# Three rounded parts in both expert stages, and a transformer front without a loop in which ScalarE swaps the rope halves

## The chip, the cores and the metric

One core of one Trainium2 chip runs the whole program. The metric is the device time of one execution in microseconds (us); lower is better. The kernel before took 4793.55 us (median of three runs, 4791.98 to 4799.23).

## The reference, cut to what matters

The program is a stack of four gated blocks, each a cross-attention stage (x0 to x3) and a feed-forward stage (f0 to f3), over 16 batches of 56 rows of 256 numbers. The change touches two feed-forward stages:

- **f1**, a transformer layer with experts. `h = layernorm(x)`; `a = rmsnorm(h)`; queries (32 heads of 128), keys and values (4 heads) are projected from `a`, rotated by their position (rope), causal attention is taken, `x2 = h + attention @ wo`; `b = rmsnorm(x2)`; a sigmoid router picks 8 of 32 experts for each row. Then

```
y = x2 + shared(b) + sum over e of weight[row, e] * expert_e(b)
expert(b) = (silu(b @ Wg) * (b @ Wu)) @ Wd        # 256 -> 128 -> 256
x = x + tanh(gate) * y
```

- **f3**, a token mixture: the same with 8 experts and a shared one, without attention and without the residual; here a row's weight multiplies the gate half as well, ahead of silu.

Rope on a head vector of two halves (lo, hi): `lo' = lo*cos - hi*sin`, `hi' = hi*cos + lo*sin`.

## The kernel before, in words

The rows stay in SBUF as eight tiles of 128 (two batches of 64 slots, 56 of them used). Engines wait for one another on counted semaphores only, and each engine's instruction order is written by hand. A `Banks` object hands PSUM banks round: PE's `take` waits until the bank's last user has released it (`copied`), the reader's `get` waits until PE has filled it.

**The front of f1** is `transformer_front` (L2332). `front_plan(TILES)` writes one list of steps; every engine walks that same list and issues its own part of each step. The letters: P norms a tile (layernorm, then rmsnorm), PT turns the normed rows into columns, V projects the values, R one of nine rope groups of a tile (group 0 the four key heads, 1 to 8 four query heads each; 8 PE matmuls), S the scores of 8 pairs of heads, N the normalising of the softmax, T the transposing of probabilities, O attention times values, A the output projection, H0 to H3 what follows attention (residual sum and second norm, columns, router logits, routing weights). The first tile's nine groups stand alone ahead of S (the prologue, in which P of tile 1 lies too); after that the V and R of tile u+1 are laid between the S and T steps of tile u. S of a tile waits until all nine of its groups are turned (`pe.wait_ge(s["rope"], GROUPS * (u + 1))`). TILES is 4, and a loop (`nc.Fori(0, PAIRS // TILES)`, L2406) runs the list twice, so there are two prologues and two ends.

A rope group goes through three engines: ACT copies the 128x512 bank out of PSUM (`raw`, L2616) and so releases it; DVE multiplies by cos (`turn`, L2513) and the upper 64 partitions by sin into the lower half (L2515), POOL the lower 64 by sin into the upper half (L2670), and DVE adds (L2522). The causal mask (`mask_scores`) is a DVE multiplication with a 0/1 table and a second DVE operation, L2534, that adds a table.

**The experts** of f1 (prefix f1b) and of f3 (f3b) are one function, `experts` (L2777). For each expert and each half of the 896 rows (448 columns: a job), PE makes the gate and the up product (`up`, L2860, two matmuls each), ACT takes silu (`a_part`, L2907), DVE multiplies the up product by the row's weight (`b_part`, L2891), POOL multiplies the two (`act`, L2918), and PE adds the down product into four PSUM banks that are kept over all experts (`down`, L2868, two matmuls). In f3, DVE first multiplies the gate product by the weight (L2886). All matmuls are fp32, and `down` of a job is issued behind `up` of the next. The work is cut into blocks, at whose ends all engines meet and semaphores are cleared (L95): one that loads, one for the shared expert, and one per round of 8 experts (4 in f3), the rounds in a loop. SP loads an expert's three arrays (`wgu`, `wd`, and `weight`, a row broadcast to 128 partitions) into a slot once the slot's last `down` is done.

## Time and profile before

| | us |
|---|---|
| median of three runs | 4793.55 (4791.98, 4793.55, 4799.23) |
| the profiled execution: its time, its span | 4788.1, 4786.3 |
| front of f1, from its first layernorm to the experts' first load | 1078.8 to 1664.1: 585.3 |
| experts of f1 | 1664.1 to 2008.0: 343.9 |
| experts of f3, to the end | 4674.0 to 4786.3: 112.3 |
| busy over the span: PE, DVE, ACT, POOL | 4039.2, 2614.7, 2007.9, 1614.0 |

The granted TensorE clock was 0.922 of full over the whole span. "Busy" counts the time in which an instruction runs; a row of the timeline gives an instruction's start, its duration, its engine, its line, and in brackets how long the engine had been idle and what it waited for.

### The profile page before, as it was taken

The numbers are of one execution on the slowest core, as the hardware profiler recorded it, in microseconds if no ns is written. First come the engines' busy times: TensorE is split into PE (matmuls) and PEld (weight loads), VectorE is DVE, ScalarE is ACT, GpSimd is POOL, SyncE is SP. The second block draws the span as 40 slices with busy tenths as digits, with TensorE's granted clock in tenths as the row PEclk, the third lists the DMA queues.
The fourth block names the chain that finished last, engine by engine and source line by source line (L and its number), as shares of the span: only waits on it lengthen the run. The fifth ranks groups of instructions, "written<-read, shape, count | busy, mean of one in ns | idle before, by whom it ended". The sixth has DMA issues, their size and how long they took to land. (4 is left out here: it accounts for less than half of the span.)

```text
span 4786.3 us, 79212 instructions
## 1 busy us (share of the span) xinstructions
PE 4039.2 (84%) x30154; PEld 3351.4 (70%) x30154; DVE 2614.7 (55%) x5937; ACT 2007.9 (42%) x3334; POOL 1614.0 (34%) x1130
## 2 busy tenths in 40 slices
PE   6999359996868799779988876689999999999977
PEld 5777248885756644367777764379999999999963
DVE  5787554446757511256676654545555555555542
ACT  5788223332212211146666552334444444445421
POOL 3333013332212122111111100655566556556521
PEclk9999669997989899879999998889999999999988
DMA  4333025530000033021111111601011011001002
GB/s 126 107 105 92 26 88 170 161 87 1 1 1 1 25 102 91 27 71 44 49 46 38 52 49 32 157 27 31 27 31 32 23 31 36 23 27 31 27 1 70
DMA packets 168188, 259.26 MB, mean 54 GB/s; under 512 B 75916, under 2 KB 141644, under 8 KB 159036
## 3 DMA queue, kind: packets, MB, share of 16 engines
q1 hardware_dynamic: 167820, 254.25, 17.8%
q8 instruction: 243, 3.98, 0.3%
q14 instruction: 125, 1.02, 0.1%
HBM read 236.25 MB, written 17.98 MB: 53 GB/s over the span
## 5 line engine op out<-in xcount | busy, mean ns | idle before, releaser
L692 DVE CUSTOM_DVE_ANT_0 xh_soft<-xh_s,xh_mask 128x500 f32<-128x500 f32 x768 | 487.1, 675 | 114.9 <-PE xh_s L604 109.0
L614 PE MATMUL xh_t<-tables,xh_soft 128*125 128x128 f32 x3072 | 421.2, 290 | 23.1 <-ACT xh_probsT L856 14.7
L614 PEld LDWEIGHTS xh_t<-tables,xh_soft 128*125 128x125 f32 x3072 | 379.9, 196 | 81.6 <-issue 42.2
L876 POOL TENSOR_TENSOR xh_ctx_low<-xh_ctxT,xh_ctx_high 128x1000 fp32r<-128x1000 f32 x96 | 223.8, 2349 | 560.9 <-ACT xh_ctx_high L836 557.2
L856 ACT ACTIVATE xh_probsT<-xh_t 125x512 f32<-125x512 f32 x640 | 340.2, 598 | 172.4 <-PE xh_t L614 171.9
L849 ACT ACTIVATE xh_soft<-xh_soft,xh_neg_max 128x1500 f32<-128x1500 f32 x256 | 393.2, 1542 | 23.9 <-DVE xh_neg_max L700 23.9
L1343 DVE CUSTOM_DVE_ANT_0 xg_soft<-xg_s,xgw_mask 128x500 f32<-128x500 f32 x384 | 246.5, 677 | 284.2 <-PE xg_s L1253 283.4
L1442 POOL TENSOR_TENSOR xg_soft<-xg_soft,xg_recip 128x1500 f32<-128x1500 f32 x128 | 344.0, 2687 | 10.0
L1397 ACT ACTIVATE xg_soft<-xg_soft,xg_neg_max 128x1500 f32<-128x1500 f32 x128 | 198.1, 1548 | 333.1 <-DVE xg_neg_max L1347 333.1
L1277 PE MATMUL xg_o<-xg_probsT,xg_values 125*128 125x224 f32 x1536 | 303.0, 354 | 6.2 <-ACT xg_probsT L1404 5.2
L1277 PEld LDWEIGHTS xg_o<-xg_probsT,xg_values 125*128 125x128 f32 x1536 | 287.2, 191 | 7.2 <-ACT xg_probsT L1404 5.6
L1218 PE MATMUL xg_s<-xgw_wk_high,xgw_ctx_high 128*125 128x256 f32 x768 | 227.5, 296 | 47.3 <-POOL xgw_ctx_low L1424 25.6
L1327 DVE SCALAR_TENSOR_TENSOR xg_keys_low<-xg_s,column_vectors,xg_keys_high 128x500 fp32r<-128x500 f32 x192 | 133.2, 734 | 224.7 <-ACT xg_keys_high L1383 224.4
L2860 PE MATMUL f1b_s<-f_tokT,f1b_wgu 128*128 128x448 f32 x528 | 214.7, 552 | 28.8 <-PEq L95 28.8
L2017 POOL TENSOR_SCALAR x_k_exp<-x_k_exp 125x512 f32<-125x512 f32 x96 | 142.8, 1489 | 244.1 <-ACT x_k_exp L1987 244.0
L1230 PE MATMUL xg_s<-xgw_wv_high,xgw_ctx_high 128*125 128x256 f32 x768 | 221.4, 288 | 1.8 <-DVE xg_keys_low L1327 0.3
L1218 PE MATMUL xg_s<-xgw_wk_low,xgw_ctx_high 128*125 128x256 f32 x768 | 219.1, 285 | 0.0
L1218 PE MATMUL xg_s<-xgw_wk_high,xgw_ctx_low 128*125 128x256 f32 x768 | 218.9, 285 | 0.0
L1230 PE MATMUL xg_s<-xgw_wv_high,xgw_ctx_low 128*125 128x256 f32 x768 | 216.1, 281 | 0.0
L1230 PE MATMUL xg_s<-xgw_wv_low,xgw_ctx_high 128*125 128x256 f32 x768 | 215.6, 281 | 0.0
L635 PE MATMUL xh_o<-xh_probsT,xh_values 125*32 125x112 f32 x6144 | 183.9, 268 | 15.1 <-issue 10.3
L2860 PEld LDWEIGHTS f1b_s<-f_tokT,f1b_wgu 128*128 128x128 f32 x528 | 102.4, 195 | 131.6 <-issue 131.6
(483 smaller groups left out, 10508.8 us busy)
## 6 DMA issues: line engine op xcount, KB each, us to landing
xh_ctxT<-ctxT SPq DMA_DIRECT2D x32, 1500.0 KB, 7.4
xh_values<-ctx SPq DMA_DIRECT2D x16, 1500.0 KB
x_ctxT<-ctxT SPq DMA_DIRECT2D x16, 1500.0 KB, 22.3
x_ctx_rows<-ctx SPq DMA_DIRECT2D x16, 1500.0 KB
xgw_raw<-ctxT SPq DMA_DIRECT2D x48, 500.0 KB, 4.0
f1b_weight<-f_weights SPq DMA_DIRECT2D x32, 448.0 KB, 4.5
xh_mask<-mask_BxSxS_ff SPq DMA_DIRECT2D x32, 328.1 KB
f1b_wgu<-f_wgu SPq DMA_DIRECT2D x33, 256.0 KB, 2.7
```

Source lines behind the costliest of these rows:

```text
L614: mm = pe.transpose(bank[0:KC, i * 128:(i + 1) * 128], soft[m % 8][:, n * KC:(n + 1) * KC], ident)
L692: v.tensor_tensor_reduce(soft[m % 8][:, j * THIRD:(j + 1) * THIRD], bank[:, 0:THIRD], add, 1.0, -3.0e38, ALU.add, ALU.max, tops[g % 2][:, ...
L849: a.activation(soft[m % 8][:, :], soft[m % 8][:, :], ACT.Exp, bias=neg_max[:, m % RING:m % RING + 1], accum_out=sums[:, m % RING:m % RING ...
L856: a.activation(probsT[m % 4][:, 4 * q:4 * q + 4, :], bank[0:KC, :].rearrange("p (i n) -> p i n", i=4), ACT.Copy).then_inc(copied, 1)
L876: g.tensor_tensor(ctx_low[b % copies][:, :, cols], ctxT[:, :, cols], whole(ctx_high[b % copies][:, :, cols]), ALU.subtract).then_inc(s["lo ...
L1218: mm = pe.matmul(bank[0:KC, d * 256:(d + 1) * 256], lhsT, rhs, start=(k == 0), stop=(k == len(pairs) - 1))
L1230: mm = pe.matmul(bank[0:KC, d * 256:(d + 1) * 256], lhsT, rhs, start=(k == 0), stop=(k == len(pairs) - 1))
L1277: mm = pe.matmul(out, values[:, k, group * 128:(group + 1) * 128], moving, start=(k == 0), stop=(k == NKC - 1))
L1343: v.tensor_tensor_reduce(soft[m % 3][:, cols], bank[:, 0:THIRD], mask[:, cols], 1.0, -3.0e38, ALU.add, ALU.max, tops[m % 2][:, j:j + 1]).t ...
L1397: a.activation(soft[m % 3][:, :], soft[m % 3][:, :], ACT.Exp, bias=neg_max[:, r:r + 1], accum_out=sums[:, r:r + 1]).then_inc(s["exp_done"], 1)
L1442: g.tensor_tensor(soft[m % 3][:, :], soft[m % 3][:, :], recip[:, r:r + 1].to_broadcast([128, SK]), ALU.mult).then_inc(s["p_ready"], 1)
L2860: mm = pe.matmul(bank[:, 0:HALF], wgu[i][:, k, m * 128:(m + 1) * 128], columns(k, h), start=(k == 0), stop=(k == 1))
```

## The change

**Front.** TILES is 8, so that the loop runs once. ACT copies the two 64-partition halves of a rope bank swapped into SBUF (two 64x512 copies); DVE multiplies the bank itself by cos, the swapped copy by a sin table whose sign has been exchanged (128x512), and adds; DVE releases the bank, after the cos product; POOL has no part in a group. The mask becomes one operation (times a scalar, plus a table of additive terms), so L2534 goes. The steps P and H0 are split (P, P2, P3, P4; H0, H2, H3), their pieces stand between rope groups or T steps, the router's two steps are now called H4 and H5, and P of tile u+2 begins behind T 1 of tile u, one piece a step.

**Experts.** One block holds all 33 (9) experts. Every fp32 operand is split into two rounded ones (fp32r): ACT copies the high part, DVE subtracts to get the low part, and each product becomes three matmuls, high by high, high by low, low by high (`split_parts`). SP loads into a ring of six slots that are free once the parts are made; `down` lags `up` by two jobs.

```diff
-    NH, KV, HD, TILES = 32, 4, 128, 4
+    NH, KV, HD, TILES = 32, 4, 128, 8
...
-        late = [(h, u - 1, 0) for h in ("H0", "H1", "H2", "H3")] if u else []
+        late = {n: [(op, u - 1, 0)] for n, op in ((0, "H2"), (1, "H3"), (2, "H1"), (4, "H4"), (7, "H5"))} if u else {}
+        early = dict(zip(range(5), [[op] for op in norm(u + 2)] + [[("PT", u + 2, 0)]])) if u + 2 < tiles else {}
```

DVE's part of a rope group (`turn`):

```diff
-                        sb.copied(v, ("rope", u, i))
+                        bank, copied = sb.get(v, ("rope", u, i))
+                        v.wait_ge(s["swapped"], 2 * r + 2)
...
-                        v.tensor_tensor(turned[0:64, :, :, :].rearrange("p h b q -> p (h b) q"), src[64:128, :, :, :].rearrange(
-                            "p h b q -> p (h b) q"), again(sin[64:128, :], 8), ALU.mult).then_inc(s["turned_v"], 1)
+                        v.tensor_tensor(by_cos[:, :, :, :].rearrange("p h b q -> p (h b) q"), bank[:, :].rearrange(
+                            "p (a q) -> p a q", a=8), again(cos, 8), ALU.mult).then_inc(s["cos_done"], 1)
+                        v.tensor_tensor(by_sin[:, :, :, :].rearrange("p h b q -> p (h b) q"), src[:, :, :, :].rearrange(
+                            "p h b q -> p (h b) q"), again(sin, 8), ALU.mult).then_inc(s["turned"], 1)
                         v.wait_ge(s["cos_done"], r + 1)
+                        v.sem_inc(copied, 1)
```

ACT's part:

```diff
-                            a.activation(raw[n % 2 ^ u % 2][:, :, :, :].rearrange("p h b q -> p (h b q)"), bank[:, :],
-                                         ACT.Copy).then_inc(copied, 1)
+                            for to, at in ((slice(0, 64), slice(64, 128)), (slice(64, 128), slice(0, 64))):
+                                a.activation(swapped[r % 2][to, :, :, :].rearrange("p h b q -> p (h b q)"), bank[at, :],
+                                             ACT.Copy).then_inc(s["swapped"], 1)
```

POOL's, which goes:

```diff
-                            g.tensor_tensor(by_sin[j][64:128, :, :, :].rearrange("p h b q -> p (h b) q"),
-                                            raw[j][0:64, :, :, :].rearrange("p h b q -> p (h b) q"),
-                                            again(sin[0:64, :], 8), ALU.mult).then_inc(s["turned_p"], 1)
```

In `experts`, PE's three products and the order of its jobs:

```diff
+    RING, LAG = 6, 2
...
+                        pairs = [pair for k in range(2) for pair in split_parts(
+                            wgu_high[x % 3][:, k, cols], wgu_low[x % 3][:, k, cols], tok_high[:, k, half], tok_low[:, k, half])]
...
+                for n in range(len(jobs) + LAG):
+                    if n < len(jobs):
+                        up(n)
+                    if n >= LAG:
+                        down(n - LAG)
```

DVE's job:

```diff
+                    if x < count:
+                        (wd_parts if h else wgu_parts)(x + 1)
+                    if n:
+                        act_parts(n - 1)
...
+                    if scale_gate and x:
+                        bank, done = sb.get(v, ("a", n))
+                        v.tensor_tensor(a_part[n % 2][:, :], bank[:, 0:HALF], weight[x % RING][:, part], ALU.mult).then_inc(done, 1)
+                    bank, done = sb.get(v, ("b", n))
```

ACT's job (the same two lines for the parts, then silu):

```diff
+                    if x < count:
+                        (wd_parts if h else wgu_parts)(x + 1)
+                    if n:
+                        act_parts(n - 1)
...
+                        a.activation(a_part[n % 2][:, :], bank[:, 0:HALF], ACT.Silu).then_inc(done, 1)
```

Three places show how the instructions stand. First DVE in the front's prologue, where tile 0's rope groups surround the norm of tile 1; before:

```order
L2522 TENSOR_TENSOR f1a_queriesT<-f1a_by_cos,f1a_by_sin 128x4x2x64
L208 COPY f1a_x<-x_all 128x256
L210 BN_STATS f1a_stats<-f1a_x 128x6
L212 BN_AGGR f1a_mv<-f1a_stats 128x2
L214 TENSOR_SCALAR f1a_var<-f1a_mv 128x1
L220 TENSOR_SCALAR f1a_xn<-f1a_x,f1a_mv,f1a_rstd 128x256
L2562 COPY f1a_normed<-f1a_xn 128x256
L2498 TENSOR_SCALAR f1a_ms<-f1a_ms 128x1
L2503 TENSOR_SCALAR f1a_h_row<-f1a_xn,f1a_h_rstd 128x256
L2513 TENSOR_TENSOR f1a_by_cos<-f1a_raw,tables 128x512
L2515 TENSOR_TENSOR f1a_by_sin<-f1a_raw,tables 64x512
```

and now:

```order
L2526 TENSOR_TENSOR f1a_queriesT<-f1a_by_cos,f1a_by_sin 128x4x2x64
L208 COPY f1a_x<-x_all 128x256
L210 BN_STATS f1a_stats<-f1a_x 128x6
L212 BN_AGGR f1a_mv<-f1a_stats 128x2
L214 TENSOR_SCALAR f1a_var<-f1a_mv 128x1
L2517 TENSOR_TENSOR f1a_by_cos<-f1a_s,tables 128x512
L2519 TENSOR_TENSOR f1a_by_sin<-f1a_swapped,tables 128x512
L2526 TENSOR_TENSOR f1a_queriesT<-f1a_by_cos,f1a_by_sin 128x4x2x64
L220 TENSOR_SCALAR f1a_xn<-f1a_x,f1a_mv,f1a_rstd 128x256
L2568 COPY f1a_normed<-f1a_xn 128x256
L2517 TENSOR_TENSOR f1a_by_cos<-f1a_s,tables 128x512
```

The norm's steps, which stood in one piece, now have a rope group between them; the cos product reads the bank (f1a_s) and the sin product has 128 partitions.

Second, POOL at the front's start, before:

```order
L231 TENSOR_TENSOR f1a_rstd<-f1a_var,minus_half 128x1
L2663 TENSOR_TENSOR f1a_h_rstd<-f1a_ms,minus_half 128x1
L2670 TENSOR_TENSOR f1a_by_sin<-f1a_raw,tables 64x512 x5
L231 TENSOR_TENSOR f1a_rstd<-f1a_var,minus_half 128x1
L2663 TENSOR_TENSOR f1a_h_rstd<-f1a_ms,minus_half 128x1
L2670 TENSOR_TENSOR f1a_by_sin<-f1a_raw,tables 64x512 x8
```

and now:

```order
L231 TENSOR_TENSOR f1a_rstd<-f1a_var,minus_half 128x1
L2675 TENSOR_TENSOR f1a_h_rstd<-f1a_ms,minus_half 128x1
L231 TENSOR_TENSOR f1a_rstd<-f1a_var,minus_half 128x1
L2675 TENSOR_TENSOR f1a_h_rstd<-f1a_ms,minus_half 128x1
L231 TENSOR_TENSOR f1a_rstd<-f1a_var,minus_half 128x1
L2675 TENSOR_TENSOR f1a_h_rstd<-f1a_ms,minus_half 128x1 x2
```

All 64x512 products have left POOL; one-column powers remain.

Third, DVE in the experts of f1, before (from the zeroing of yT):

```order
L2931 MEMSET f1b_yT 128x2048
L2921 UNCONDITIONAL_BRANCH
L2878 UNCONDITIONAL_BRANCH
L2893 COPY f1b_b_part<-f1b_s 128x448 x2
L2843 UNCONDITIONAL_BRANCH
L2937 UNCONDITIONAL_BRANCH
L2878 UNCONDITIONAL_BRANCH
L2891 TENSOR_TENSOR f1b_b_part<-f1b_s,f1b_weight 128x448 x16
```

and now, two jobs and a bit of the steady state:

```order
L2916 TENSOR_TENSOR f1b_b_part<-f1b_s,f1b_weight 128x448
L2889 TENSOR_TENSOR f1b_wd_low<-f1b_wd,f1b_wd_high 128x256
L2893 TENSOR_TENSOR f1b_act_low<-f1b_act,f1b_act_high 128x448
L2916 TENSOR_TENSOR f1b_b_part<-f1b_s,f1b_weight 128x448
L2884 TENSOR_TENSOR f1b_wgu_low<-f1b_wgu,f1b_wgu_high 128x512
L2893 TENSOR_TENSOR f1b_act_low<-f1b_act,f1b_act_high 128x448
L2916 TENSOR_TENSOR f1b_b_part<-f1b_s,f1b_weight 128x448
L2889 TENSOR_TENSOR f1b_wd_low<-f1b_wd,f1b_wd_high 128x256
```

Between two `b_part` there now stand the low part of the next expert's weights and the low part of the job before.

## Rows read from the trace of the kernel before

**Rows 1.** The page's first part: busy us, share of the span, instructions.

```profile
PE 4039.2 (84%) x30154; PEld 3351.4 (70%) x30154; DVE 2614.7 (55%) x5937; ACT 2007.9 (42%) x3334; POOL 1614.0 (34%) x1130
```

**Rows 2.** Windows, front: us, busy PE PEld DVE ACT POOL, clock, DMA share, GB/s.

```profile
1078.80:1123.70 44.90, 20.84 (x153) 18.09 (x153) 31.80 (x43) 7.91 (x18) 16.55 (x13) 0.73 0.00 1
1123.70:1180.80 57.10, 45.84 (x262) 37.34 (x262) 43.63 (x63) 17.30 (x34) 15.59 (x11) 0.81 0.00 1
1180.80:1243.70 62.90, 52.92 (x333) 43.83 (x333) 47.73 (x80) 18.23 (x40) 14.46 (x12) 0.95 0.01 1
1243.70:1304.00 60.30, 53.97 (x331) 45.51 (x331) 45.38 (x72) 17.98 (x36) 14.04 (x10) 0.92 0.00 1
1304.00:1371.00 67.00, 54.41 (x254) 43.37 (x254) 22.74 (x62) 14.17 (x32) 1.10 (x2) 0.86 0.00 1
1371.00:1418.90 47.90, 21.95 (x152) 18.93 (x152) 31.37 (x43) 7.90 (x18) 17.64 (x13) 0.71 0.01 2
```

**Rows 3.** Timeline of PE: the first S of three tiles, and V behind one.

```profile
1180.82 1.99 PE L2451 MATMUL f1a_s<-f1a_keysT,f1a_queriesT 128*128 128x56 f32 x16 [1.36 <-DVE f1a_queriesT L2522]
...
1243.71 3.66 PE L2451 MATMUL f1a_s<-f1a_keysT,f1a_queriesT 128*128 128x56 f32 x16 [6.42 <-DVE f1a_queriesT L2522]
1247.17 3.74 PE L2434 MATMUL f1a_s<-f1w_wv,f1a_in_T 128*128 128x512 f32 x4
1254.40 1.89 PE L2451 MATMUL f1a_s<-f1a_keysT,f1a_queriesT 128*128 128x56 f32 x16
...
1304.04 3.66 PE L2451 MATMUL f1a_s<-f1a_keysT,f1a_queriesT 128*128 128x56 f32 x16 [5.65 <-DVE f1a_queriesT L2522]
```

**Rows 4.** Timeline, end of the first prologue: rope operations with POOL beside them, and without.

```profile
1118.72 1.26 POOL L2670 TENSOR_TENSOR f1a_by_sin<-f1a_raw,tables 64x512 f32<-64x512 f32 x1 [2.15 <-ACT f1a_raw L2616]
1118.73 1.80 DVE L2515 TENSOR_TENSOR f1a_by_sin<-f1a_raw,tables 64x512 f32<-64x512 f32 x1
...
1121.41 0.69 DVE L2513 TENSOR_TENSOR f1a_by_cos<-f1a_raw,tables 128x512 f32<-128x512 f32 x1
1122.14 0.69 DVE L2515 TENSOR_TENSOR f1a_by_sin<-f1a_raw,tables 64x512 f32<-64x512 f32 x1
```

**Rows 5.** Groups by line: busy us, mean ns, idle: the mask's second operation.

```profile
L2534 DVE TENSOR_TENSOR f1a_soft<-f1a_soft,tables 128x448 f32<-128x448 f32 x32 | 20.0, 625 | 1.1
```

**Rows 6.** Windows, experts of f1 and f3: start and steady work (columns as rows 2).

```profile
1664.10:1679.80 15.70, 0.00 (x0) 0.03 (x1) 1.76 (x1) 0.03 (x1) 0.00 (x0) 0.50 0.88 298
1679.80:1998.60 318.80, 306.09 (x792) 152.08 (x792) 41.20 (x66) 37.11 (x67) 74.44 (x66) 0.98 0.23 72
...
4674.00:4683.00 9.00, 0.00 (x0) 0.00 (x0) 1.76 (x1) 0.00 (x0) 0.00 (x0) 0.50 0.75 226
4683.00:4776.00 93.00, 87.03 (x216) 42.31 (x216) 21.22 (x34) 12.14 (x21) 20.32 (x18) 0.95 0.17 56
```

**Rows 7.** Timeline of one job of f1's experts.

```profile
1704.14 0.62 DVE L2891 TENSOR_TENSOR f1b_b_part<-f1b_s,f1b_weight 128x448 f32<-128x448 f32 x1 [3.89 <-PE f1b_s L2860]
...
1704.90 1.13 POOL L2918 TENSOR_TENSOR f1b_act<-f1b_a_part,f1b_b_part 128x448 f32<-128x448 f32 x1 [3.37 <-DVE f1b_b_part L2891]
...
1707.15 0.54 ACT L2907 ACTIVATE f1b_a_part<-f1b_s 128x448 f32<-128x448 f32 x1 [3.97 <-PE f1b_s L2860]
...
1708.65 0.62 DVE L2891 TENSOR_TENSOR f1b_b_part<-f1b_s,f1b_weight 128x448 f32<-128x448 f32 x1 [3.88 <-PE f1b_s L2860]
```

**Rows 8.** Timeline of PE in x2: rounded (fp32r) parts, 500 columns each.

```profile
2150.55 0.38 PE L550 MATMUL xh_s<-xh_ctx_high,xh_wkvT_high 128*128 128x500 f32 x1
2150.77 0.39 PE L550 MATMUL xh_s<-xh_ctx_low,xh_wkvT_high 128*128 128x500 f32 x1
```

**Rows 9.** Groups by line, x1: DVE's making of a low part (x in 1000 columns).

```profile
L1938 DVE TENSOR_TENSOR x_low<-x_ctxT,x_high 128x1000 fp32r<-128x1000 f32 x48 | 57.3, 1195 | 32.5 <-ACT x_high L1966 32.5
```

**Rows 10.** The page's DMA issues: an expert's first array, us from issue to landing.

```profile
f1b_wgu<-f_wgu SPq DMA_DIRECT2D x33, 256.0 KB, 2.7
```

**Rows 11.** Window of 100 us in x2 (columns as rows 2).

```profile
2050.00:2150.00 100.00, 86.22 (x691) 70.05 (x692) 64.18 (x156) 49.05 (x74) 17.46 (x10) 0.83 0.16 54
```

More of the change, by code:

```diff
@@ L2315, in front_plan @@
         some = AHEAD[u > 0][4]
-        plan += late[:1] + ahead[:some] + [("N", u, 3)]
-        ahead, late = ahead[some:], late[1:]
+        plan += [("H0", u - 1, 0)] * (u > 0) + ahead[:some] + [("N", u, 3)]
+        ahead = ahead[some:]
         for n in range(8):
@@ new lines, in experts, with arrived, token_columns @@
+        order = [count] + list(range(count))
+        jobs = [(x, h) for x in range(count + 1) for h in range(2)]
+        for n in range(len(jobs)):
+            sb.number(("a", n), ("b", n))
+        sb.number(*[("y", i) for i in range(PAIRS)])
+        def arrived(eng, x):
+            eng.wait_ge(s[f"weights_in{x % RING}"], 16 * sum(2 if e == 0 else 3 for e in range(x % RING, x + 1, RING)))
+        def token_columns(k):
+            return tokT[:, k, :, :, :].rearrange("p t b q -> p (t b q)")
@@ L2944, in _, with up @@
             @block.tensor
             def _(pe):
+                def up(n):
+                    x, h = jobs[n]
+                    pe.wait_ge(s["wgu_low"], x + 1)
+                    half = slice(h * HALF, (h + 1) * HALF)
+                    for m, key in enumerate((("a", n), ("b", n))):
+                        bank, filled = sb.take(pe, key)
+                        cols = slice(m * 128, (m + 1) * 128)
+                        pairs = [pair for k in range(2) for pair in split_parts(
+                            wgu_high[x % 3][:, k, cols], wgu_low[x % 3][:, k, cols], tok_high[:, k, half], tok_low[:, k, half])]
+                        for k, (lhsT, rhs) in enumerate(pairs):
+                            mm = pe.matmul(bank[:, 0:HALF], lhsT, rhs, start=(k == 0), stop=(k == len(pairs) - 1))
+                        mm.then_inc(filled, 1)
@@ new lines, in down @@
+                def down(n):
+                    x, h = jobs[n]
+                    pe.wait_ge(s["wd_low"], x + 1)
+                    pe.wait_ge(s["act_low"], n + 1)
+                    for o in range(2):
+                        cols = slice(o * 128, (o + 1) * 128)
+                        pairs = split_parts(wd_high[x % 3][:, cols], wd_low[x % 3][:, cols], act_high[n % 2][:, :], act_low[n % 2][:, :])
+                        for k, (lhsT, rhs) in enumerate(pairs):
+                            mm = pe.matmul(sums[o][h][:, 0:HALF], lhsT, rhs, start=(x == 0 and k == 0),
+                                           stop=(residual is None and x == count and k == 2), skip_group_check=True)
+                    mm.then_inc(s["down_done"], 1)
@@ new lines, in _ @@
+                for k in range(2):
+                    a.activation(tok_high[:, k, :], token_columns(k), ACT.Copy).then_inc(s["tok_high"], 1)
+                wgu_parts(0)
+                wd_parts(0)
+                for n, (x, h) in enumerate(jobs):
+                    if x < count:
+                        (wd_parts if h else wgu_parts)(x + 1)
+                    if n:
+                        act_parts(n - 1)
+                    if scale_gate and x:
+                        sb.copied(a, ("a", n))
+                        a.activation(a_part[n % 2][:, :], a_part[n % 2][:, :], ACT.Silu).then_inc(s["silu_done"], 1)
+                    else:
+                        bank, done = sb.get(a, ("a", n))
+                        if n >= 2:
+                            a.wait_ge(s["act_ready"], n - 1)
+                        a.activation(a_part[n % 2][:, :], bank[:, 0:HALF], ACT.Silu).then_inc(done, 1)
+                        sb.copied(a, ("a", n))
+                        a.sem_inc(s["silu_done"], 1)
@@ L2970, in _ @@
                                      sums[o][h][:, 0:HALF].rearrange("p (t q) -> p t q", q=SQ), ACT.Copy).then_inc(s["drained"], 1)
-            @block.vector
-            def _(v):
-                for i in range(PAIRS):
-                    bank, done = sb.get(v, ("y", i))
-                    v.scalar_tensor_tensor(out=core.x[:, i, :], in0=bank[:, 0:D], scalar=core.gates[:, gate:gate + 1],
-                                           in1=core.x[:, i, :], op0=ALU.mult, op1=ALU.add).then_inc(done, 1)
+            @block.gpsimd
+            def _(g):
+                for n, (x, h) in enumerate(jobs):
+                    g.wait_ge(s["silu_done"], n + 1)
+                    sb.copied(g, ("b", n))
+                    if n >= 2:
+                        g.wait_ge(s["act_low"], n - 1)
+                    g.tensor_tensor(act[n % 2][:, :], a_part[n % 2][:, :], b_part[n % 2][:, :], ALU.mult).then_inc(s["act_ready"], 1)
         st.reset()
-        st.reset(st.kept)
 def transformer_moe(nc, core, w, gate, ahead):
@@ L2986, in transformer_moe @@
         transformer_front(nc, core, w, residual, tokT, ahead)
-        experts(nc, core, "f1b", gate, tokT, residual, w["f1_wgu"], w["f1_wd"], w["f1_weights"], 32, False, 8)
+        experts(nc, core, "f1b", gate, tokT, residual, w["f1_wgu"], w["f1_wd"], w["f1_weights"], 32, False)
 def token_moe(nc, core, w, gate):
```

309 lines of the change are left out of this document (127 added, 182 removed).

## Prediction

> **What bounds the kernel now.** I read four views: the page's totals, windows cut by stage, PE's timeline at the seams of a stage, and the groups by line for prices. The totals say that PE is busy for 84% of the span and DVE for 55% [rows 1], so a gain must come out of PE's work or PE's waits; they do not say in which stage. The windows cut the front of f1 at the first S of each tile [rows 2]. There the second and later tiles take 62.9 and 60.3 us with PE busy for 53 to 54 of them, the prologue takes 44.9 us with PE busy for 20.8 and DVE for 31.8, and the second round of the loop pays a whole prologue again, 47.9. So DVE bounds the prologues, and PE bounds the tiles apart from a wait at each seam. PE's timeline shows that wait: the first S stands 6.42 us for DVE's last rope group [rows 3]. Its 16 matmuls then take 3.66 us instead of the 1.89 of the next S, and V behind it 3.74: PE works at half its clock after the long wait, while after the 1.36 us wait of the tile before S took 1.99 [rows 3]. In the experts PE is busy for 306 of 318.8 us at a granted clock of 0.98, the other engines for 37 to 74 [rows 6]: here PE's own work is the bound, at 4.51 us a job (from one `b_part` to the next, 1708.65 less 1704.14) [rows 7].
>
> **The front.** A rope group on DVE is three operations. Alone they take 0.69 us each; with POOL's operation beside it DVE's sine product took 1.80 [rows 4]. The change takes POOL out, and its sine product has 128 partitions at the same 512 columns, so I cost it at 0.69 as the cosine product is. A group goes from about 3.4 us to 3 x 0.69 and two small gaps, 2.2. The cosine product reads PSUM now; `b_part`, with one PSUM operand, takes 0.62 for 448 columns [rows 7] and the mask's operation, all in SBUF, 0.625 [rows 5], so that costs nothing. ACT makes two copies of 512 columns where it made one, 0.6 each (silu's 0.54 for 448 columns [rows 7], by proportion): 9 x 0.6 = 5.4 us a tile more on an engine busy for 18 of 60 [rows 2], hidden, except 0.6 us of latency in each last group. If half-height copies cost half, that latency goes too; it is the lower bound.
>
> Prologue: nine groups, 1.25 us less each, 44.9 - 11 = 34. Tile 0, whose window holds the nine groups of tile 1, also loses 11: 57.1 to 46, about what PE is busy there. A middle tile: 60.3, less the 5.65 of wait at its end [rows 3], less 1.8 for S at half clock, less about 2 for V (half of 3.74), leaves 50.7 of PE work. Not all of the wait goes: the last group still needs ACT's two copies and DVE's three operations, 1.2 + 2.1 us, against the last O steps that PE has in hand, so I keep 2 us of wait and 1.8 of slow clock: 54.5. The ends are 51.5 (the last group fully hidden) and 60 (PE waits as now, for the spread norm steps stand in DVE's queue ahead of the group). The mask takes 4 x 0.62 = 2.5 us off DVE in every tile: in the middle tiles it lies under PE, and in the last, where DVE feeds T, I take it in full, 67.0 to 64.5. The split norm steps do the same work; POOL's one-column powers are now alone on POOL, so I cost them at nothing; if they stood in a rope group's way, that is the upper end of the tile.
>
> One pass of eight tiles: 34 + 46 + 6 x 54.5 + 64.5 = 471.5 us for 585.3. **Front: -113**, between -131 and -80 by the ends of the six tiles.
>
> **The experts of f1.** PE first. An fp32 job is 12 records of 0.376 us. Rounded parts run at 0.22 us for 500 columns [rows 8], so 0.203 by proportion for 448 and 0.187 to 0.22 at most; 18 of them are 3.65 us. Then the chain that the parts put into a job, on DVE's queue: `b_part` 0.62, POOL's `act` 1.13 and 0.14 to reach it [rows 7], ACT's high part at 0.57 (silu is 0.54 [rows 7]), DVE's low part at 0.62 (448 columns as the mask's operation; 1.195 for 1000 columns in x1 [rows 9]), and then the next `b_part`. Between `b_part` and POOL stands the low part of the next expert's weights, 0.69 for 512 columns or 0.43 for 256, which DVE issues at once. I let POOL wait for it in full, since the pair of 1.26 and 1.80 [rows 4] shows that two such operations do not run together. That makes 3.77 and 3.5 us in turn, 3.64 on average: level with PE. I take 3.70. If the two did run together, PE's 3.65 would hold, 3 us less for the stage; if the loser always took the 1.1 us that the rope operation lost, 4.2.
>
> The Trainium skill says the same in SBUF — State Buffer, Terms: the port pair that VectorE and GpSimd share is an exclusive lock, held for a whole instruction. This speaks against the new subtractions, and the trace agrees (1.80 us for 0.69); by that rule the sum is the one with POOL waiting, without it the two expert stages together would be some 12 us shorter.
>
> The start: in place of the loading block of 15.7 us [rows 6], 2.7 us for the first array to land [rows 10], high and low part of it 1.3, DVE's low parts of all rows (896 columns each, 1.08 by rows 9) 2.2, and about 1 for hops, 7.2. Loading code for one long block I cost at nothing; if it came late, a stop like those between blocks would stand in its place, of which there are four, 5 us each (318.8 less 66 x 4.51, [rows 6, 7]). SP's loads go six experts ahead, and a load takes 2.7 us against 7.4 for an expert, so they are hidden; without that cover each late load would cost its landing once. Those four stops go. Sum: 7.2 + 3.8 (cold start, what S and V lose behind a long wait [rows 3]) + 66 x 3.70 + 0.8 (the last chain) + the same 9.4 us end = 265.4, against 343.9. **-79**, between -82 (3.65) and -46 (4.2).
>
> **The experts of f3.** The same, with one more DVE operation of 0.62 in the chain, the gate product: 0.62 more than 3.64 on average, 4.26 us against PE's 3.65. So DVE's chain bounds it: 16 jobs x 4.26 + 2 x 3.7 = 75.6, with start 7.2, cold 3.8 and the same 10.3 us end 97, against 112.3. **-15**, between -25 (PE-bound) and -7 (4.8).
>
> **Sum.** 113 + 79 + 15 = 207 off the profiled execution's 4788.1 gives 4581. The median of the runs shown is 5 us above that execution: **4586 us**. About 0.2% (10 us) is what a measurement of this kernel can tell from no change.
>
> **Rivals.** *The seam stays.* The spread norm steps and router steps delay the last rope group as much as POOL did, and PE waits 5 to 6 us at each tile, at half clock behind it. For: the wait is for DVE's last group, and DVE's queue holds the same number of steps. Against: DVE loses about 12 us of work a tile. Six tiles at 60 give +33: 4619.
>
> *The experts' chain is longer.* Low parts and POOL's product delay each other, in both directions, as the rope operations did (0.69 to 1.80). At 4.5 us a job f1's stage is where it was but for its seams, +53, and f3 at 5.1 adds 13: 4652. Against: DVE and POOL are idle for three quarters of a job now [rows 6].
>
> *Slower than before: PE falls to half its clock in the experts.* Now PE issues without pause at 0.98. Afterwards it waits a little in each job, 0.05 us in f1, 0.6 in f3, as in x2, where PE busy for 86% had a clock of 0.83 [rows 11]. At half clock 18 matmuls take 3.65 x 3.66 / 1.89 = 7.1 us; 66 jobs cost 222 more than forecast and f3's 18 cost 52: 4860. It decides from three quarters of these matmuls on; f1's stage alone at half clock gives 4808. Against: short waits did not do it (1.36 us, S at 1.99 [rows 3]), and the matmuls themselves fill PE.
>
> The Trainium skill tells of this case in TensorE: Matmul & The Clock Gate, A second HAM failure mode: psum-queue depth-cycling: a kernel that cycled PSUM banks and let PE idle briefly between groups had a clock that swung. The experts cycle four banks, so it would be 4860 by that; no row here shows it for gaps under 1 us.
>
> *The change does not do what it says.* ACT's two copies cost full time and sit behind exp and the T and O copies, so DVE waits for the swap instead of POOL. It would look like the first rival, and is in its chance.
>
> **How the numbers follow.** Forecast, both stages near the sum (4565 to 4605): 0.60. Seam stays: 0.15. Both better, seam hidden and f3 PE-bound (18 + 10 less, 4558): 0.07. Longer chain: 0.11. Half clock in a part, f3 or some of f1 (4630 to 4780): 0.04. Half clock throughout, slower: 0.03. The range from 4545 to 4650 leaves out the last two, a third of the longer chain and a little of the better end, about 0.13. Faster by over 0.2%: 0.96, within: 0.01, slower: 0.03.
>
> **What would show it.** Right: one prologue near 34 us; DVE's sine product at 0.69 throughout; the first S of a tile waiting about 2 us; `b_part` to `b_part` 3.7 us in f1 and 4.3 in f3, POOL's product starting after DVE's low part; the clock near 1 in both stages. Wrong: S waits of 5 us and more; POOL's or DVE's operations stretched past 1.5 us in the experts; matmuls 0.39 us apart there; or a gap at the start of the long block while its code is loaded.

## The result, and the profile after

The changed kernel takes 4569.78 us (median of four runs, 4567.26 to 4584.0) where the kernel before took 4792.76 beside it: 0.9538 of its time, interval 0.9517 to 0.956. Forecast were 4586 us in a range from 4545 to 4650. The profiled execution has a span of 4565.5 us, 220.8 less than before. Stage by stage, from the same events in both traces:

| | before | forecast | after | gain: forecast, measured |
|---|---|---|---|---|
| front of f1 | 585.3 | 471.5 | 474.2 (1078.87 to 1553.02) | 113, 111 |
| experts of f1 | 343.9 | 265.4 | 259.9 (to 1812.94) | 79, 84 |
| experts of f3 | 112.3 | 97 | 89.4 (4476.1 to the end) | 15, 23 |

The three gains make 218 us; the other 3 are spread over stages that were not touched.

The page's totals of the changed kernel, which answer to [rows 1]:

```profile
PE 3923.5 (86%) x30658; PEld 3421.6 (75%) x30658; DVE 2624.7 (57%) x6077; ACT 2142.5 (47%) x3578; POOL 1509.0 (33%) x1058
```

PE lost 116 us of work, and its share rose: waits went too. DVE's total hardly moved, since what it lost in the front it got back as subtractions in the experts. The windows of the changed kernel, cut as [rows 2] and [rows 6] (stretch, us, busy PE PEld DVE ACT POOL, clock, DMA share, GB/s); first the prologue, tiles 0, 1, 2, 6 and 7, then start and steady work of f1's experts, then of f3's:

```profile
1078.80:1113.40 34.60, 21.04 (x152) 18.17 (x152) 21.89 (x43) 13.53 (x27) 2.22 (x4) 0.80 0.00 1
1113.40:1163.50 50.10, 43.84 (x262) 36.02 (x262) 32.58 (x59) 22.77 (x42) 1.10 (x2) 0.85 0.00 1
1163.50:1220.10 56.60, 52.44 (x334) 44.35 (x333) 35.85 (x77) 25.11 (x50) 1.65 (x3) 0.97 0.01 1
1220.10:1275.10 55.00, 50.73 (x334) 43.01 (x334) 35.84 (x76) 24.52 (x49) 1.65 (x3) 1.00 0.01 1
...
1439.90:1491.90 52.00, 50.35 (x331) 42.88 (x331) 33.99 (x68) 23.39 (x45) 0.55 (x1) 1.00 0.01 1
1491.90:1553.00 61.10, 50.73 (x254) 40.67 (x254) 20.25 (x58) 13.96 (x33) 1.10 (x2) 0.91 0.01 1
1553.00:1559.50 6.50, 0.00 (x0) 0.00 (x0) 2.68 (x4) 2.71 (x4) 0.00 (x0) 0.50 0.69 212
1559.50:1802.90 243.40, 242.53 (x1182) 224.24 (x1182) 115.59 (x199) 101.79 (x197) 78.58 (x66) 0.99 0.34 109
...
4483.00:4555.00 72.00, 69.44 (x324) 62.23 (x324) 48.28 (x70) 29.14 (x54) 21.32 (x18) 0.97 0.25 82
```

In the prologue DVE is busy for 21.9 us instead of 31.8 with the same 43 instructions, and the prologue is 10 us shorter. The middle tiles run at a clock of 1.00 instead of 0.92 to 0.95. PE's timeline shows the seam, as [rows 3] did:

```profile
1113.45 3.67 PE L2452 MATMUL f1a_s<-f1a_keysT,f1a_queriesT 128*128 128x56 f32 x16 [7.63 <-DVE f1a_queriesT L2526]
...
1220.15 1.99 PE L2452 MATMUL f1a_s<-f1a_keysT,f1a_queriesT 128*128 128x56 f32 x16 [1.57 <-DVE f1a_queriesT L2526]
```

The first S behind the prologue still waits 7.63 us and runs at half clock (granted 0.50, the lower of PE's two levels); from tile 2 on the wait is 1.57 and S takes 1.99. In a middle tile (tile 4, 1330 to 1385 us) DVE's cosine and sine products take, by the groups by line:

```profile
L2517 DVE TENSOR_TENSOR f1a_by_cos<-f1a_s,tables 128x512 f32<-128x512 f32 x9 | 6.2, 690 | 8.7 <-ACT f1a_swapped L2627 8.6
L2519 DVE TENSOR_TENSOR f1a_by_sin<-f1a_swapped,tables 128x512 f32<-128x512 f32 x9 | 6.1, 681 | 0.0
```

0.69 and 0.68 us: the cosine product out of PSUM costs what it did out of SBUF [rows 4], and the wide sine product no more than the half one. ACT's two half-height copies take 0.59 us each, what the sum had; DVE waits 8.6 us a tile for them.

In f1's experts two jobs look so, on DVE and then on POOL (two timelines of the changed kernel):

```profile
1646.57 0.63 DVE L2916 TENSOR_TENSOR f1b_b_part<-f1b_s,f1b_weight 128x448 f32<-128x448 f32 x1 [0.41 <-PE f1b_s L2842]
1648.51 0.69 DVE L2884 TENSOR_TENSOR f1b_wgu_low<-f1b_wgu,f1b_wgu_high 128x512 fp32r<-128x512 f32 x1 [1.31 <-ACT f1b_wgu_high L2931]
1649.13 0.63 DVE L2893 TENSOR_TENSOR f1b_act_low<-f1b_act,f1b_act_high 128x448 fp32r<-128x448 f32 x1
1650.22 0.63 DVE L2916 TENSOR_TENSOR f1b_b_part<-f1b_s,f1b_weight 128x448 f32<-128x448 f32 x1 [0.46 <-PE f1b_s L2842]
1650.76 0.41 DVE L2889 TENSOR_TENSOR f1b_wd_low<-f1b_wd,f1b_wd_high 128x256 fp32r<-128x256 f32 x1
```

```profile
1647.33 1.16 POOL L2979 TENSOR_TENSOR f1b_act<-f1b_a_part,f1b_b_part 128x448 f32<-128x448 f32 x1 [2.44 <-issue]
1650.98 1.21 POOL L2979 TENSOR_TENSOR f1b_act<-f1b_a_part,f1b_b_part 128x448 f32<-128x448 f32 x1 [2.49 <-issue]
```

`b_part` to `b_part` is 3.65 us, and DVE waits for PE's bank in each: PE bounds the stage, with 18 matmuls 0.203 us apart (PE is busy for 242.53 of the 243.40 us above). DVE does not issue the low part of the weights at once: it waits 1.31 us for ACT's high part, and starts when POOL's product has just ended (1647.33 + 1.16 = 1648.49). ACT's high part in turn waits for the slot that a `down` three experts back frees:

```profile
1647.77 0.63 ACT L2931 ACTIVATE f1b_wgu_high<-f1b_wgu 128x512 fp32r<-128x512 f32 x1 [1.83 <-PE f1b_sum L2853]
```

In the other job of an expert, the smaller low part (`wd_low`, 256 columns, 0.41 us) starts at 1650.76, ahead of POOL's product at 1650.98. That product then takes 1.21 us for 1.16, so it loses 0.05 us.

### The profile page after: what moved, and what is told of

The parts are those of the page before. It is cut to its first block and busy times, and to the rows that moved or that the text cites. A ratio compares the mean times of both kernels' runs of the same rounds, so it can differ in the third digit from the quotient of the medians.

```text
span 4565.5 us, 80253 instructions
## 1 busy us (share of the span) xinstructions
PE 3923.5 (86%) x30658; PEld 3421.6 (75%) x30658; DVE 2624.7 (57%) x6077; ACT 2142.5 (47%) x3578; POOL 1509.0 (33%) x1058
## 5 line engine op out<-in xcount | busy, mean ns | idle before, releaser
L1375 ACT ACTIVATE xg_squares<-xg_rows 125x512 f32<-125x512 f32 x192 | 119.8, 632 | 165.3 <-DVE xg_rows L1312 165.3
L1262 PEld LDWEIGHTS xg_t<-tables,xg_soft 128*125 128x125 f32 x1536 | 187.1, 187 | 10.1 <-issue 0.4
```

Of the source, the lines that this page charges most:

```text
L1262: mm = pe.transpose(bank[0:KC, i * 128:(i + 1) * 128], soft[m % 3][:, n * KC:(n + 1) * KC], ident)
```

## The experiments

**The two halves alone.** The changed front with the expert stages of before, and the reverse (cut to one call, as the first differs from the changed kernel; the function `experts` of before comes with it):

```diff
-        experts(nc, core, "f1b", gate, tokT, residual, w["f1_wgu"], w["f1_wd"], w["f1_weights"], 32, False)
+        experts(nc, core, "f1b", gate, tokT, residual, w["f1_wgu"], w["f1_wd"], w["f1_weights"], 32, False, 8)
```

> The changed front with the expert stages of before. Theory (three separate gains that add up): the front takes 474 us as in the changed kernel, f1's experts 344 and f3's 112 as before, so about 111 us off: 4682. Rival (the stages help one another, for instance by the code or the clock that one leaves to the next): the front is over 480 or the experts differ by over 3 us from before.

> The changed expert stages behind the front of before. Theory: the front takes 585 us, f1's experts 260, f3's 89, so 107 us off: 4686; with the run of the front alone this adds up to the whole within 5 us. Rival: it doesn't add up, more than 10 us are missing or over.

The front alone gave 4668.45 us for 4789.56 (ratio 0.9744, 0.9728 to 0.976), the experts alone 4681.91 (0.9781, 0.9765 to 0.9797). The product of the ratios is 0.953, the whole 0.9538: two gains that add up within the noise. By medians the halves give 121 and 108 us, 229 together for the whole's 223: 6 apart where the expectation allowed 5, while the four executions of the front alone spread from 4660 to 4679. By stage, the front took 474.3 us, f1's experts behind it 344.9; in the other run f1's experts took 259.4, f3's 91.5 from their first load (88.9 in the changed kernel), and the front 591.4, 6 more than before. The changed kernel run once more had such a front as well, 480.5 for 474.2, with one tile at a clock of 0.92: that much the front varies by itself, and smaller differences below decide nothing.

**The loop back.** The changed kernel with the list run twice:

```diff
-    NH, KV, HD, TILES = 32, 4, 128, 8
+    NH, KV, HD, TILES = 32, 4, 128, 4
...
-                            layernorm_start(v, s, step, ln, core.x[:, u, :])
+                            layernorm_start(v, s, step, ln, tile_of(core.x, t * TILES + u))
```

> Changed kernel with TILES 4, so that the front's list runs twice. Theory (a second prologue, a second tile 0 and a second end are paid): two rounds of 34.6 + 50.1 + 55 + 52 + 61 = 253 us, front 505, +31 against the changed kernel. Rival (the loop costs little now that POOL is out of the prologue): under +15.

The front took 515.6 us, 41 more. So the single pass is worth 41 of the front's 111 us, even with the short prologue; the expectation had left out that tile 1 is 1.6 us longer than a middle tile (3.2 us in two rounds) and the restart between the rounds (3.8: last tile and prologue took 99.5 for 61.1 + 34.6), and tile 0 took 51.7 for 50.1 in both rounds.

**The norms in one piece**, at the places of before:

```diff
...
-        late = {n: [(op, u - 1, 0)] for n, op in ((0, "H2"), (1, "H3"), (2, "H1"), (4, "H4"), (7, "H5"))} if u else {}
-        early = dict(zip(range(5), [[op] for op in norm(u + 2)] + [[("PT", u + 2, 0)]])) if u + 2 < tiles else {}
+        late = {n: [(op, u - 1, 0)] for n, op in ((0, "H1"), (3, "H4"))} if u else {}
+        early = {0: norm(u + 2), 4: [("PT", u + 2, 0)]} if u + 2 < tiles else {}
...
```

> Changed kernel, the norm steps back in one piece at their old places (P behind T 1, H0 H2 H3 together, H1, H4, H5 where H1 to H3 stood). Theory (POOL leaving the rope groups is what shortens the seam): S waits 1 to 2.5 us, middle tiles 54.9 to 56, front 474 to 482. Rival (the spreading is what does it): S waits 5 us and more and runs at half clock, middle tiles 58 to 60, front 495 and more.

The front took 478.0 us, and S waits as in the changed kernel (tiles 4 and 5):

```profile
1328.08 2.32 PE L2451 MATMUL f1a_s<-f1a_keysT,f1a_queriesT 128*128 128x56 f32 x16 [1.57 <-DVE f1a_queriesT L2525]
1384.02 1.99 PE L2451 MATMUL f1a_s<-f1a_keysT,f1a_queriesT 128*128 128x56 f32 x16 [1.58 <-DVE f1a_queriesT L2525]
```

With POOL out of the groups, the spreading shortens no seam; the 3.8 us more are within what the front varies. They lie mostly in tile 0 (51.9 us) and in tiles 3, 4 and 6, which had a granted clock of 0.94 to 0.97 and took 55.4 to 57.4. The tiles at full clock (1, 2 and 5) are shorter than a middle tile of the changed kernel, 54.07 us for 54.95; tile 5:

```profile
1384.02:1438.09 54.07, 51.09 (x333) 43.36 (x333) 36.27 (x76) 24.39 (x49) 1.64 (x3) 1.00 0.01 1
```

In this tile PE's matmuls of the normed rows wait 0.1 us in all, where they wait 2.6 in the changed kernel. So the spreading saves nothing here and costs about 0.9 us a tile.

**POOL back.** The rope of before (one ACT copy, half of the sine product on POOL) with the norms spread and one pass:

```diff
-                            for to, at in ((slice(0, 64), slice(64, 128)), (slice(64, 128), slice(0, 64))):
-                                a.activation(swapped[r % 2][to, :, :, :].rearrange("p h b q -> p (h b q)"), bank[at, :],
-                                             ACT.Copy).then_inc(s["swapped"], 1)
+                            a.activation(raw[n % 2 ^ u % 2][:, :, :, :].rearrange("p h b q -> p (h b q)"), bank[:, :],
+                                         ACT.Copy).then_inc(copied, 1)
...
+                            g.tensor_tensor(by_sin[j][64:128, :, :, :].rearrange("p h b q -> p (h b) q"),
+                                            raw[j][0:64, :, :, :].rearrange("p h b q -> p (h b) q"),
+                                            again(sin[0:64, :], 8), ALU.mult).then_inc(s["turned_p"], 1)
```

> Changed kernel with the rope of before (one ACT copy, POOL's 64x512 sine product beside DVE's), norms spread and one pass as in the changed kernel. Theory (POOL's leaving shortens the prologue and the seam): prologue 45 us for 34.6, tile 0 near 60 for 50, S waits 4 to 6 us, middle tiles 58 to 60: front +40 to +50 against the changed kernel's 474. Rival (with the norms spread, the seam stays short even with POOL): middle tiles stay at 55, front +20.

The front took 545.3 us, 71 more: both expectations were too low, and the place was another. Middle tiles take 64.7 to 66.2 us, the prologue 43.4. The wait at the seam is only 2.3 us, but PE waits 6.04 us inside the tile for a normed row, as its timeline (tile 3 of this run) shows:

```profile
1314.46 1.99 PE L2452 MATMUL f1a_s<-f1a_keysT,f1a_queriesT 128*128 128x56 f32 x16 [2.31 <-DVE f1a_queriesT L2525]
...
1367.50 0.47 PE L236 MATMUL f1a_t<-tables,f1a_h_row 128*128 128x128 f32 x1 [6.04 <-DVE f1a_h_row L2506]
```

POOL's timeline just before shows the norm's power between two sine products:

```profile
1357.23 1.73 POOL L2680 TENSOR_TENSOR f1a_by_sin<-f1a_raw,tables 64x512 f32<-64x512 f32 x1 [3.05 <-issue]
1360.49 1.01 POOL L2673 TENSOR_TENSOR f1a_h_rstd<-f1a_ms,minus_half 128x1 f32<-128x1 f32 x1 [1.53 <-DVE f1a_queriesT L2525]
1361.57 2.70 POOL L2680 TENSOR_TENSOR f1a_by_sin<-f1a_raw,tables 64x512 f32<-64x512 f32 x2
```

The power waits 1.53 us for DVE to finish the group ahead, and DVE's next step of the norm, at 1367.09, stands behind a group whose half POOL makes after that and behind 2.4 us of the router's steps. A norm cut into steps between rope groups is as late as those groups. So I read it.

The 71 us are not the price of spreading the norms while POOL is in the groups. With the tiles of [rows 2], where POOL is in and the norms are whole, one pass of eight tiles would take 44.9 + 57.1 + 5 x 62.9 + 60.3 + 67.0 = 544 us, an estimate, since no run has this combination; this run took 545. By it POOL costs some 70 us either way, and the spreading moves PE's wait from the seam (6.42 us, [rows 3]) into the tile (6.04). The loop's 41 and POOL's 71 make 112, the front's whole gain.

**The mask in two operations:**

```diff
-                                               in1=again(c[:, C_ADD1:C_ADD1 + SQ], 8), op0=ALU.mult,
-                                               op1=ALU.add).then_inc(copied, 1)
+                                               in1=again(c[:, C_KEEP0:C_KEEP0 + SQ], 8), op0=ALU.mult,
+                                               op1=ALU.mult).then_inc(copied, 1)
...
+                        v.tensor_tensor(work[:, :, :], work[:, :, :], again(c[:, C_ADD1:C_ADD1 + SQ], 8), ALU.add).then_inc(s["v"], 1)
```

> Changed kernel with the mask of before (two DVE operations). Theory (it lies under PE in the middle tiles): middle tiles 55 us, last tile 61.1 + 2.5, tile 0 up to 2.5 more, front +3 to +6. Rival (DVE's queue sets the seam): S waits 1.57 + 2.5 us, middle tiles 57.5, front +15 to +20.

The front took 475.2 us, middle tiles 55, seam waits 1.57: nothing that shows. The last tile was shorter (59.4 us for 61.1), but at a granted clock of 0.95 for 0.91; PE stood idle in it for 10.8 us instead of 10.4, so the second operation costs about half a microsecond there, not 2.5.

**Two products of three** in both expert stages, so that the output lacks the low part of the weights:

```diff
-                            wgu_high[x % 3][:, k, cols], wgu_low[x % 3][:, k, cols], tok_high[:, k, half], tok_low[:, k, half])]
+                            wgu_high[x % 3][:, k, cols], wgu_low[x % 3][:, k, cols], tok_high[:, k, half], tok_low[:, k, half])[:2]]
...
-                        pairs = split_parts(wd_high[x % 3][:, cols], wd_low[x % 3][:, cols], act_high[n % 2][:, :], act_low[n % 2][:, :])
+                        pairs = split_parts(wd_high[x % 3][:, cols], wd_low[x % 3][:, cols], act_high[n % 2][:, :], act_low[n % 2][:, :])[:2]
...
```

> Changed kernel with the third product (low by high) left out of every up and down of both expert stages, so that the output lacks that part; PE's work of a job falls from 3.65 to 2.44 us and the other engines' stays. Theory (f1 is bound by PE, f3 by DVE's and POOL's chain, which happens to be as long): f1's job falls to the length of its chain, 3.1 to 3.3 us, 25 to 35 us less; f3's job stays at 3.65. Rival (PE bounds both): f1's experts 60 us less or more, f3's 15 or more. Third theory (short waits of PE in each job take its clock to half): granted clock under 0.7 in f1's experts and jobs longer than the chain.

This takes PE's work from 3.65 to 2.44 us a job and so shows what the chain takes. POOL's timeline in f1 and in f3:

```profile
1681.20 1.16 POOL L2979 TENSOR_TENSOR f1b_act<-f1b_a_part,f1b_b_part 128x448 f32<-128x448 f32 x1 [1.94 <-DVE f1b_act_low L2893]
...
1687.44 1.15 POOL L2979 TENSOR_TENSOR f1b_act<-f1b_a_part,f1b_b_part 128x448 f32<-128x448 f32 x1 [1.94 <-DVE f1b_act_low L2893]
```

```profile
4494.79 1.16 POOL L2979 TENSOR_TENSOR f3b_act<-f3b_a_part,f3b_b_part 128x448 f32<-128x448 f32 x1 [2.50 <-ACT f3b_a_part L2953]
4498.44 1.16 POOL L2979 TENSOR_TENSOR f3b_act<-f3b_a_part,f3b_b_part 128x448 f32<-128x448 f32 x1 [2.49 <-ACT f3b_a_part L2953]
```

In f1 two jobs take 6.24 us, 3.12 each: the chain is half a microsecond shorter than PE's work. In f3 a job takes 3.65 exactly as with three products: there the chain sets it, and it happens to be as long as PE's work. f1's experts took 228.0 us, 32 less, and f3's 87.9 from their first load, 1 less. PE now waits in every job, and its clock does not fall (windows of 100 and 40 us in f1 and f3):

```profile
1600.00:1700.00 100.00, 86.26 (x387) 69.78 (x386) 69.48 (x97) 49.16 (x97) 37.91 (x33) 1.00 0.44 137
4490.00:4530.00 40.00, 27.97 (x124) 22.43 (x124) 28.94 (x42) 16.34 (x31) 12.69 (x11) 0.99 0.04 13
```

At 70% busy with a wait of 0.9 to 1 us in each job of f3 the granted clock is 0.99. DVE's subtraction meets POOL's product in this run, and shows who waits:

```profile
1681.21 1.69 DVE L2884 TENSOR_TENSOR f1b_wgu_low<-f1b_wgu,f1b_wgu_high 128x512 fp32r<-128x512 f32 x1
```

It starts 0.01 us behind POOL's (1681.20) and takes 1.69 for 0.69: it stood until POOL's product had ended (1682.36), and ends 0.54 us behind that, 0.15 sooner than its own 0.69 would have it.

**Down one job behind up** instead of two:

```diff
-    RING, LAG = 6, 2
+    RING, LAG = 6, 1
```

> Changed kernel with down one job behind up instead of two. Theory (PE has 3.66 us of work between the end of an up product and its down, the chain takes 3.3): f1's experts within 5 us of the changed kernel's 260, f3's up to 5 longer. Rival (the lag is what keeps PE from waiting): PE waits 0.5 us or more in each job, f1's experts 30 us longer.

f1's experts took 275.3 us, 15 more: three times the bound of the theory and half of the rival's. Two jobs take 7.64 (POOL at 1697.65 and 1705.29). Here the low part is issued right behind `b_part` and ahead of POOL, and now POOL is the one that stands:

```profile
1705.08 0.68 DVE L2884 TENSOR_TENSOR f1b_wgu_low<-f1b_wgu,f1b_wgu_high 128x512 fp32r<-128x512 f32 x1
...
1705.29 1.48 POOL L2979 TENSOR_TENSOR f1b_act<-f1b_a_part,f1b_b_part 128x448 f32<-128x448 f32 x1 [2.71 <-issue]
```

1.48 us for 1.16. With this lag the `down` that frees the slot is done a job earlier, and ACT makes the high part right behind its silu (from 1703.96, after a wait of 0.17 us instead of 1.83). The lag of two gives the chain slack, and it also places the subtraction behind POOL's product.

Not all of the 15 us need be the lag's. In parts of this run matmuls without a wait stood 0.207 us apart, and so they did in three other runs (the loop, the norms in one piece, the rows first below) whose `experts` keep the lag of two: there a job of f1 took 3.72 us, and the stage 263.1 and 264.4 in the first two, at the same granted clock of 1.00. In five runs with the same `experts` and 0.203 it was 259.4 to 260.2. What sets the spacing is open; up to 5 of the 15 us can be this.

**The slow starts.** The rows' low parts ahead of the first weights' on DVE; then that and idle work for PE in its long waits, in two amounts. The first two ran beside the changed kernel on one chip. The last:

```diff
-                wgu_parts(0)
                 for k in range(2):
                     v.wait_ge(s["tok_high"], k + 1)
...
+                wgu_parts(0)
                 wd_parts(0)
...
+                for _ in range(13):
+                    pe.matmul(sums[0][0][:, 0:128], ident, ident, start=True, stop=True, skip_group_check=True)
                 pe.wait_ge(s["tok_low"], 2)
...
+                            if (u, n) == (0, 0):
+                                for _ in range(32):
+                                    pe.matmul(ab.tiles[0][:, 0:128], ident, ident, start=True, stop=True, skip_group_check=True)
```

> Changed kernel; in both expert stages DVE makes the rows' low parts ahead of the first weights' low part instead of behind it. Theory (the start is bound by DVE's queue, where 2.1 us of rows' work stand behind a wait for the load): the first matmul comes 7.3 us after the first load is issued in place of 6.5 + the 2 it now waits, that is about 2 us earlier in each stage: f1's first matmul 4.4 to 5 us after its first load is issued (now 6.56), f3's likewise (now 6.42). Rival (the load's landing or ACT's parts set it): less than 0.7 us earlier.

> The run before, and PE does idle work where it now waits: 10 identity matmuls ahead of each expert stage and 14 ahead of the first S of tile 0, into PSUM banks that are started afresh later. Theory (the slow stretches behind the long waits are PE at half its clock after idling): the first matmuls of the expert stages are 0.20 us apart instead of 0.37 after at most 1.5 us, tile 0's first S takes 1.9 to 2.0 instead of 3.67; about 2.3 us less in each expert stage and 3 to 5 in tile 0, with the earlier start 10 to 13 us less than the changed kernel, 4555 to 4560 where that takes 4570. Rival (the first matmuls are slow for another reason, such as loads landing beside them): the spacings stay, only 4 us less.

> As the run before with idle work, but enough of it to last until the wait ends: 32 identity matmuls ahead of the first S of tile 0 (7.5 us of the 7.63 that PE waits there, at 0.117 us a record, as 28 records took 3.29 us) and 13 ahead of each expert stage. Theory (the clock falls in the wait itself: in the run before 4.50 us of wait were left and S took 3.66): with less than 1.5 us of wait left S takes 1.9 to 2.0, the tile's slow start goes, tile 0 takes 45 to 47 us instead of 50; the experts' slow start is 1 to 2.5 us instead of 3.1 (it was 5.8 without idle work); 4552 to 4560. Rival (idle work doesn't count, or the fall comes from the S matmuls themselves): S at 3.66 again, tile 0 at 50.

> The changed kernel once more on this chip, for comparison with the two runs beside it: ratio to before 0.952 to 0.956.

With the rows first the first matmul came 4.68 us after the first load in f1 (6.57 in the changed kernel beside it), and 4.60 in f3 for 6.50; neither stage was shorter for it in that run. f1's took 262.0 us for 259.8, with matmuls 0.207 us apart. f3's took 88.8 from its first load for 88.7: POOL's first product came 10.8 us behind that load instead of 12.2, but from the last product to the end took 15.9 instead of 14.4, since the last `down` ran at the lower level (granted 0.50 for 1.00). The length of the wait ahead of it does not tell: in the first run of the changed kernel PE ran on at the upper level behind the same wait (first the run with the rows first, then that one):

```profile
4557.75 0.71 PE L2853 MATMUL f3b_sum<-f3b_act_high,f3b_wd_high 128*128 128x448 f32 x1 [2.17 <-DVE f3b_act_low L2893]
```

```profile
4553.19 0.44 PE L2853 MATMUL f3b_sum<-f3b_act_high,f3b_wd_high 128*128 128x448 f32 x1 [2.17 <-DVE f3b_act_low L2893]
```

The smaller amount of idle work ended 4.50 us before S, and S was slow still; the larger left 0.49 us:

```profile
1110.50 3.66 PE L2455 MATMUL f1a_s<-f1a_keysT,f1a_queriesT 128*128 128x56 f32 x16 [4.50 <-DVE f1a_queriesT L2529]
```

```profile
1105.72 7.31 PE L2449 MATMUL f1a_a<-tables 128*128 128x128 f32 x64
1113.52 1.99 PE L2455 MATMUL f1a_s<-f1a_keysT,f1a_queriesT 128*128 128x56 f32 x16 [0.49 <-DVE f1a_queriesT L2529]
...
1554.99 0.57 PE L2845 MATMUL f1b_s<-f1b_tok_high,f1b_wgu_high 128*128 128x448 f32 x1
1555.39 0.37 PE L2845 MATMUL f1b_s<-f1b_tok_low,f1b_wgu_high 128*128 128x448 f32 x1
```

The granted clock in this S is 1.00, in the one before 0.50. Tile 0 then takes 46.3 us for 50.1 (48.7 to 50.3 in six runs of the same front), and the first experts' matmuls are 0.2 us apart from the second on, where the changed kernel's stay 0.37 apart for 5.8 us. So the slow starts are PE at its lower level after an idle wait, and a cause that can be taken away. In time that version gave 4561.63 us (ratio 0.9532, 0.9518 to 0.9547; 4552 to 4560 were expected), the smaller amount 4562.34 (0.9533, 0.952 to 0.9546), the changed kernel beside that 4567.32 (0.9539, 0.9525 to 0.9553). The trace of the last accounts for 7 us (front 470.2 for 474.2, f1's experts 256.5 for 259.9; f3's stayed, 88.5 from its first load for 88.9); the intervals overlap, so that it beats the changed kernel is seen in its stages and not settled by its times.

## Why the prediction was right, point by point

- **The front, -113 forecast, -111 measured.** The group at 2.2 us and the prologue at 34 held (34.6). The middle tile came out at 54.95 for 54.5: PE's work is the 50.7 worked out, the seam's wait 1.57 for 2; the 1.8 us of slow clock kept behind it did not come, and in its place PE waits 2.6 us inside the tile for a normed row, which the sum did not have and which is not there with the norms in one piece:

```profile
L236 PE MATMUL f1a_t<-tables,f1a_h_row 128*128 128x128 f32 x2 | 0.6, 300 | 2.6 <-DVE f1a_h_row L2506 2.6
```

  (groups by line of the changed kernel, PE in tile 4). That the sum comes out to 3 us is partly luck, since steps that were off cancel: tile 0 is 50.1 for 46, because PE still starts it at half clock behind a wait of 7.63 us (the run with idle work gives the 46), and tile 1 56.6 for 54.5, while tile 6 is 52.0 for 54.5 and the last tile 61.1 for 64.5.
- **The mask, 2.5 us in the last tile,** is not there: with the second operation back PE idles about 0.5 us more in it. That step is wrong by four fifths of its size. The last tile is shorter by 5.9 us for other reasons, of which I had not counted the largest: its first S no longer starts at half clock, and PE is busy for 50.7 us of it and not for 54.4, at 0.91 and not 0.86 [rows 2]. The other 2.2 us are less idle time of PE, of which the mask has about 0.5; the rest no run takes apart.
- **The spread norms** were costed at nothing. They save nothing, and at full clock they cost 0.9 us a tile: the wait of 2.6 us for a normed row comes with them. The step that costed the pieces at nothing was off by that. The rival of a seam that stays because of them falls with the same run.
- **The experts of f1, -79 forecast, -84 measured.** 0.203 us a matmul was exact. It does not follow from the 0.22 read off two rows of [rows 8], which gives 0.197 by proportion; it does from the 0.227 that these matmuls keep over a longer stretch (six in 1.36 us, 2150.55 to 2151.91). The start was 6.5 for 7.2. A job took 3.65 for the 3.70 chosen. The step that failed is that POOL waits in full for the low part of the next weights: for the larger one DVE waits for ACT's high part first, and its subtraction comes behind POOL's product; the smaller one does come first, but POOL loses 0.05 us to it and not 0.43. The chain is 3.12, not 3.64, and PE bounds the stage alone. That two such operations do not run together was right (1.69 for 0.69, 1.48 for 1.16); which came first was right in one job of two.
- **The experts of f3, -15 forecast, -23 measured.** The chain bounds it, as forecast, at 3.65 and not 4.26. The part of the weights lies beside POOL's product and ACT's high part instead of between them. The chain also goes another way than the sum had it: behind the gate product comes ACT's silu (POOL waits for it in the rows of the run with two products), and `b_part` runs beside that; silu's 0.58 us stand in for `b_part`'s 0.62, so the mistake does not show in the number. And DVE's operations follow one another 0.54 us apart where I put 0.62 each:

```profile
4504.91 0.62 DVE L2893 TENSOR_TENSOR f3b_act_low<-f3b_act,f3b_act_high 128x448 fp32r<-128x448 f32 x1 [0.36 <-ACT f3b_act_high L2940]
4505.45 0.62 DVE L2913 TENSOR_TENSOR f3b_a_part<-f3b_s,f3b_weight 128x448 f32<-128x448 f32 x1
4505.99 0.61 DVE L2916 TENSOR_TENSOR f3b_b_part<-f3b_s,f3b_weight 128x448 f32<-128x448 f32 x1
```

- **The rival of half clock** is refuted for the steady work: 0.99 and 1.00 with a wait in every job. The Trainium skill's account of brief idling between groups (TensorE: Matmul & The Clock Gate, A second HAM failure mode: psum-queue depth-cycling) does not show here, though four banks are cycled. In these runs every first S behind a wait of 4.36 us or more was slow. Below that the wait alone does not tell: 2.17 us ended at either level in f3, 1.57 mostly at the upper.
- **The rule on the shared port pair** (the Trainium skill, SBUF — State Buffer, Terms: an exclusive lock for a whole instruction) agrees with both collisions above, each way round, to 0.15 us: 1.16 and 0.69 one after the other would end that much later than the rows do.

## What to carry to other kernels

Ask of each operation that a change adds not only how long it takes but what it waits for: the low parts did not stand in the chain because their input came late enough to put them beside other work. An engine that serves two chains ties them together: taking POOL out of the rope groups was worth some 70 us of the front, and cutting the norm into steps moved a wait and saved nothing. Where a chain and the busiest engine come out level on paper, cut the engine's work in a trial: what is left is the chain.

## What the runs showed of the hardware that was not expected

DVE operations of 448 columns without a wait between them follow one another 0.54 us apart though each is shown with 0.62. Matmuls of 448 columns stood 0.203 us apart in most runs and 0.207 in some, at the same granted clock. The same front varied by 6 us between runs of the same kernel (474.2 and 480.5), with single stretches at a granted clock of 0.92 behind the same wait of 1.57 us that left others at 1.00. And 64 records of idle matmuls, with no use for their result, kept PE at its upper level through a wait that otherwise ended at the lower.
